# A four-stage network with two routers: the first router's slot arithmetic moved from VectorE to GpSimd

**Profiler page.** One profiled execution on the slowest core, in us unless ns is written; L12 is line 12 of the kernel. 1 busy time (PEld: TensorE's weight loads), 2 busy tenths in 40 slices (PEclk: granted clock), 3 DMA queues, 4 the chain that ended last, 5 costly groups with the idle time before them and its releaser, 6 DMA issues.

```text
span 723.4 us, 14401 instructions
## 1 busy us (share of the span) xinstructions
PE 590.4 (82%) x3728; PEld 528.1 (73%) x3729; DVE 493.7 (68%) x1707; ACT 253.8 (35%) x536; POOL 391.9 (54%) x399
## 2 busy tenths in 40 slices
PE   2799888897978687779999999999988799668840
PEld 2678777786878587667888897878877599668730
DVE  4899889888658475855767767668566677345635
ACT  2544324431335263443413414132230155235420
POOL 3123677757577777860222645516234577777760
PEclk9899999998869889989999999989998699979975
DMA  9430221133656568630214324101211366668959
GB/s 320 140 101 16 74 75 60 67 119 111 179 154 193 169 158 292 195 105 1 34 26 66 81 59 82 52 16 59 67 53 46 111 188 196 189 174 264 305 178 347
DMA packets 65271, 92.60 MB, mean 128 GB/s; under 512 B 9894, under 2 KB 49713, under 8 KB 65206
## 3 DMA queue, kind: packets, MB, share of 16 engines
q1 hardware_dynamic: 41688, 41.68, 19.9%
q0 software_dynamic: 18592, 40.18, 17.5%
q10 hardware_dynamic: 4928, 9.97, 4.5%
HBM read 47.35 MB, written 48.62 MB: 133 GB/s over the span
## 4 chain that ended last, share of the span: by engine, by line
PE 40%; DVE 16%; issue 14%; POOL 11%; DMA 8%; SPq 3%; ACT 2%; POOLq 0%; DVEq 0%; ACTq 0%
POOL slots L979 6%; PE ps L648 5%; PE ps L430 4%; PE ps L265 3%; PE ps L267 3%; PE ps L266 3%; DMA chosen<-work,DEST 3%; PE ps L409 3%; PE ps L495 3%; PE ps L508 3%; DMA work<-slots 2%; PE ps L509 2%; PE ps L510 2%; POOL chosen L1028 2%; DVE work L1165 2%
## 5 line engine op out<-in xcount | busy, mean ns | idle before, releaser
L979 POOL DMA_INDIRECT slots<-XNR,IDX x128 | 141.1, 1102 | 115.4 <-DVE IDX L1254 81.7
L1028 POOL DMA_INDIRECT chosen<-work,DEST x160 | 169.6, 1060 | 52.8 <-issue 38.6
L814 ACT ACTIVATE work<-ps,GW 128x256 f32<-128x256 f32 x160 | 67.2, 472 | 113.8 <-PE ps L511 60.8
L495 PE MATMUL ps<-con,work 128*128 128x128 f32 x320 | 55.3, 302 | 38.6 <-DMA work<-slots 20.5
L495 PEld LDWEIGHTS ps<-con,work 128*128 128x128 f32 x320 | 39.9, 155 | 45.1 <-issue 29.0
L409 PE MATMUL ps<-wout_s,work 128*128 128x256 f32 x256 | 64.6, 402 | 0.0
L508 PE MATMUL ps<-we_h,win_h 128*128 x160 | 51.4, 321 | 8.0 <-DVE win_l L1420 8.0
L409 PEld LDWEIGHTS ps<-wout_s,work 128*128 128x128 f32 x256 | 49.8, 204 | 6.8
L508 PE MATMUL ps<-we_h,XH 128*128 x160 | 51.0, 319 | 2.7 <-DVE XL L1420 2.7
L1408 DVE TENSOR_TENSOR IND<-BESIDE,EC 128x2 f32<-128x2 f32 x80 | 12.8, 160 | 59.0 <-DMA chosen<-work,DEST 56.9
L886 ACT ACTIVATE work<-ps 128x256 f32<-128x256 f32 x32 | 12.3, 384 | 110.6 <-PE ps L616 58.8
(11 more groups left out here) (181 smaller groups left out, 1628.4 us busy)
## 6 DMA issues: line engine op xcount, KB each, us to landing
work<-slots SPq DMA_DIRECT2D x160, 130.0 KB
work<-chosen ACTq DMA_DIRECT2D x8, 1024.0 KB
slots<-PAD SPq DMA_DIRECT2D x32, 130.0 KB
X<-chosen POOLq DMA_DIRECT2D x8, 512.0 KB, 5.9
out<-X SPq DMA_DIRECT2D x8, 512.0 KB
work<-chosen SPq DMA_DIRECT2D x4, 1024.0 KB, 8.9
X<-x SPq DMA_DIRECT2D x1, 3072.0 KB, 18.8
chosen<-work,DEST POOLq DMA_INDIRECT x160
```

Of the source, the lines that this page charges most:

```text
L495: last = pe.transpose(ET4[j][:, at:at + P], XR[:, 2 * j + v, c * P:(c + 1) * P], ident)
L814: act.mul(YO[:, s, :], GB[j % 2][:, v * D:(v + 1) * D], GW[:, s:s + 1]).then_inc(e_y, 1)
L979: pool.indirect_dma_start(out=slots[half], out_offset=bass.IndirectOffsetOnAxis(ap=IDX[parity][:, j:j + 1], axis=0), in_=XNR[parity][:, t, ...
L1028: pool.indirect_dma_start(out=chosen[half], out_offset=bass.IndirectOffsetOnAxis(ap=DEST[:, s:s + 1], axis=0), in_=YO[:, s, :], in_offset= ...
```

**Old kernel.**

| | before |
|---|---|
| median of 3 | 722.3 us |
| lowest, highest | 721.96, 725.43 us |
| the profiled execution | 725.35 us, span 723.4 us |
| TensorE matmul busy | 590.4 us (82%) |
| VectorE busy | 493.7 us (68%) |
| ScalarE busy | 253.8 us (35%) |
| GpSimd busy | 391.9 us (54%) |

**Task.**

```python
x = x + attn_a(layernorm(x))     # silu(x @ Win + b), decaying scan, @ Wout
x = x + ffn(layernorm(x))
x = x + attn_b(layernorm(x))
x = x + ffn(layernorm(x))

def ffn(x, Wg, bg, We, be):      # 8 experts, the best 2 of each token
    gate = softmax(x @ Wg + bg)
    vals, idx = top_k(gate, 2)
    gate_sparse = einsum('bsk,bske->bse', vals, one_hot(idx, 8))
    gate_sparse = gate_sparse / sum(gate_sparse)
    y = einsum('bsi,eoi->bseo', x, We) + be
    return einsum('bseo,bse->bso', y, gate_sparse)
```

**Change tried.** For the first router (`f == 0`) `route_slots` leaves VectorE. ScalarE copies the ranks from PSUM to a tile RANKS in SBUF (`ranks_copy`), and GpSimd computes the slots from it (`first_slots`) right ahead of the scatters of the same sequence; the sum over eight experts becomes three halving additions. The power of the next layer norm (`inv_std`) moves from behind the scatters and `we_low` to a place between the sixth and the seventh scatter, and `we_low` behind the eighth. For the last two sequences `first_slots` stands in `first_half`: once behind `route_inv_std`, once behind the eleventh pair of sends. The count of the second half's slots on VectorE moves two pairs later. The second router stays as it was.

```diff
@@ tensor: route_transposes
-                    pe.wait_ge(r_next, r)
+                    pe.wait_ge(r_next if f else r_copied, r)
@@ scalar
+            def ranks_copy(b):
+                act.wait_ge(r_rank, b + 1)
+                if after_first(b):
+                    act.wait_ge(r_next, b)
+                act.activation(RANKS[:, :], GB[3][:, 0:(T + 1) * NE], ACT.Copy).then_inc(r_copied, 1)
@@ scalar: a_body, behind inner(b + 1) and route_columns(b - 2)
+                if ranks:
+                    ranks_copy(b - 2)
@@ scalar: last_routing
+                elif after == 9 and f == 0:
+                    ranks_copy(B - 1)
@@ scalar: experts, behind the first two slot_high
+                if n == 0:
+                    ranks_copy(B - 2)
@@ gpsimd
+            def first_slots(b, parity):
+                r = b
+                wait_apart(pool, r_copied, r + 1)
+                if not isinstance(b, int) or b % HALF:
+                    wait_apart(pool, r_next, r)
+                elif r:
+                    pool.wait_ge(pad_idx, r // HALF)
+                else:
+                    pool.wait_ge(fills_v, 3)
+                pool.tensor_tensor(POS[:], RANKS[:, 0:T * NE].rearrange("p (t e) -> p t e", t=T),
+                                  NEXT[:, :].unsqueeze(1).to_broadcast([P, T, NE]), ALU.add).then_inc(r_pos, 1)
+                wait_apart(pool, r_pos, r + 1)
+                pool.tensor_tensor(NEXT[:, :], NEXT[:, :], RANKS[:, T * NE:(T + 1) * NE], ALU.add).then_inc(r_next, 1)
+                pool.tensor_tensor(PICK[:], MASK[:], POS[:].unsqueeze(2).to_broadcast([P, T, 2, NE]), ALU.mult).then_inc(r_pick, 1)
+                wait_apart(pool, r_pick, r + 1)
+                for i, w in enumerate((4, 2)):
+                    pool.tensor_tensor(PICK[:, :, :, 0:w], PICK[:, :, :, 0:w], PICK[:, :, :, w:2 * w], ALU.add).then_inc(r_half, 1)
+                    wait_apart(pool, r_half, r * 2 + i + 1)
+                pool.tensor_tensor(SLOT[:], PICK[:, :, :, 0], PICK[:, :, :, 1], ALU.add).then_inc(r_slot, 1)
+                wait_apart(pool, r_cols, r + 1)
+                pool.tensor_scalar(XNR[parity][:, :, R_W2], XNR[parity][:, :, R_DW], -0.5, 0.5, ALU.mult, ALU.add)
+                pool.tensor_copy(XNR[parity][:, :, R_E1], EI[:, :, 0])
+                wait_apart(pool, r_slot, r + 1)
+                pool.tensor_copy(IDX[parity][:, :], SLOT[:].rearrange("p t k -> p (t k)")).then_inc(r_idx, 1)
@@ gpsimd: a_body
                 if routed:
-                    scatter(b - 2, 0, parity)
-                we_low(b, parity)
+                    first_slots(b - 2, parity)
+                    scatter(b - 2, 0, parity, range(3))
                 if has3:
                     inv_std(b + 3, LN_A)
+                if routed:
+                    scatter(b - 2, 0, parity, range(3, T))
+                we_low(b, parity)
@@ gpsimd: first_half
                     route_inv_std(B - 1, f)
+                    first_slots(B - 2, 0)
                     scatter(B - 2, f, 0)
...
                         if after == 0:
+                            if f == 0:
+                                first_slots(B - 1, 1)
@@ vector: route_choice, ahead of writing GAP, EI and MASK
                     dve.wait_ge(r_cols, r)
+                    dve.wait_ge(r_idx, r)
@@ vector: a_body
-                if ranks:
-                    route_slots(b - 2, 0, parity)
@@ vector: last_routing
-                elif after == 10:
-                    route_slots(B - 1, f, 1)
+                counted = 10 if f else 12
+                if after == counted:
+                    if f:
+                        route_slots(B - 1, 1)
                     count_slots(2 * f + 1)
-                elif 11 <= after < 15:
-                    tile_table(2 * f + 1, (after - 11,))
+                elif counted < after <= counted + 4:
+                    tile_table(2 * f + 1, (after - counted - 1,))
@@ vector: experts
                 if n == 0:
                     route_moments(B - 1, 0)
-                    route_slots(B - 2, 0, 0)
```

More of the change, by code:

```diff
@@ L177, in build @@
         PAD = sb("PAD", [P, ROW])
+        RANKS = sb("RANKS", [P, (T + 1) * NE])
         USED_f, USED = sb("USED_f", [1, NE // 2]), sb("USED", [1, 4 * NE // 2], I32)
@@ L222, in build @@
             sem("r_" + n) for n in ("mask", "both", "cols", "rank", "pos", "next", "pick", "slot", "idx"))
+        r_copied, r_half = sem("r_copied"), sem("r_half")
         r_scattered = [sem("r_scattered0"), sem("r_scattered1")]
@@ L963, in route_inv_std, with scatter @@
                 pool.tensor_tensor(rrstd[:, :], rveps[:, :], minus_half[:, :], ALU.pow).then_inc(r_rs, 1)
-            def scatter(b, f, parity):
+            def first_slots(b, parity):
[22 more added lines that the diff above has]
+                pool.tensor_copy(IDX[parity][:, :], SLOT[:].rearrange("p t k -> p (t k)")).then_inc(r_idx, 1)
+            def scatter(b, f, parity, tiles=range(T)):
                 count = f * B + b + 1
@@ L971, in scatter @@
                 pool.wait_ge(r_cols, count)
-                for t in range(T):
+                for t in tiles:
                     scatter_tile(b, parity, t)
@@ L1233, in route_choice, with route_slots @@
                 dve.tensor_tensor(BOTH[:], MASK[:, :, 0, :], MASK[:, :, 1, :], ALU.add).then_inc(r_both, 1)
-            def route_slots(b, f, parity):
-                r = f * B + b
+            def route_slots(b, parity):
+                r = B + b
                 dve.wait_ge(r_rank, r + 1)
@@ L1240, in route_slots @@
                     dve.wait_ge(r_next, r)
-                elif r:
+                else:
                     dve.wait_ge(pad_idx, r // HALF)
@@ L1455, in last_routing @@
                     route_choice(B - 1, f)
-                elif after == 10:
-                    route_slots(B - 1, f, 1)
+                counted = 10 if f else 12
+                if after == counted:
+                    if f:
+                        route_slots(B - 1, 1)
                     count_slots(2 * f + 1)
-                elif 11 <= after < 15:
-                    tile_table(2 * f + 1, (after - 11,))
-                elif f == 0 and (after < 7 or after >= 15):
+                elif counted < after <= counted + 4:
+                    tile_table(2 * f + 1, (after - counted - 1,))
+                if after and f == 0 and (after < 7 or after >= 15):
                     trig_argument(after - 1 if after < 7 else after - 9)
@@ L1552, in b_body @@
                 if ranks:
-                    route_slots(b - 2, 1, parity)
+                    route_slots(b - 2, parity)
                 if has2:
@@ L1579, in b_body @@
                 if not has1:
-                    route_slots(b - 1, 1, 1 - parity)
+                    route_slots(b - 1, 1 - parity)
                 if has3:
```

**Estimate beforehand.** VectorE was taken to pace the first layer's loop, GpSimd to be full in the expert rounds; -5 + 2 + 6.6 = +3.6 us, about +3 after small waits, gave 725.2 us, range 718.5 to 730.0.

**Effect.** The edit cost 1.7% of the run time.

| | before | with the change |
|---|---|---|
| median | 723.87 us (4 runs) | 735.79 us (4 runs) |
| lowest, highest | 721.96, 726.25 us | 733.07, 740.43 us |
| the profiled execution, span | 725.35, 723.4 us | 733.07, 731.2 us |
| GpSimd busy, VectorE busy | 391.9, 493.7 us | 413.0, 490.5 us |

The ratio is 1.017, 95% interval 1.0105 to 1.0234: slower, by some 12 us.

What follows compares the result with a forecast made beforehand.

Steps and rivals of the forecast that it cites:

- The relief of VectorE: First layer's loop: taking the slots off VectorE saves 1.55 us in one body, about 1.1 in the next; four bodies, some 5 us.
- The price of the nine operations: GpSimd, per batch: 0.25 to 0.36 us each, with gaps about 3.3 us; the loop has roughly that to spare.
- The last two bodies: Loop's end: VectorE already waits 0.79 us for GpSimd's power; 3.3 us more before eight scatters gives back some 2 us.
- The expert rounds: GpSimd is full there; the last two batches' slots, 6.6 us, lie on the path to the last send.
- the chance on slower: Whole kernel: slower was given 0.42, same 0.43, faster 0.15.
- the strongest way to the other side: Small operations at half the estimate, scatters lose their slow first two: loop keeps 5 us, rounds pay 3; 718 to 720 us.

**Why the prediction was wrong.**

The cause of the measured loss: the nine small operations per sequence, which compute the slots, go to GpSimd, which has no room for them in the last two bodies of the first layer's loop and in the expert rounds, while in the bodies before them the relief of VectorE is eaten up. With GpSimd computing only sequences 0 to 3, in the four bodies in which VectorE has its full work, the kernel took 723.25 us beside 726.3 (ratio 0.9955, 0.9919 to 0.9992), against 735.79 beside 723.87 with all eight (1.017). With sequences 0 to 5 on GpSimd the ratio was 1.0065, with sequences 6 and 7 alone 1.007. The kernel with sequences 0 to 3 keeps the change's new order of GpSimd's other work, so that order is not the cause. Below, a sequence's moments are the mean and variance that the router's layer norm needs, and the time at which GpSimd takes them up serves as a mark: from the moments of sequence 0 to those of 5 is the loop up to its last two bodies, from 5 to 7 these two, and from 7 to the third moments of the layer behind the rounds the rounds.

**The relief of VectorE, forecast at -5 us: the loop up to its last two bodies gained nothing (+0.4 us).** The prediction counted the time of the slots on VectorE as won and took GpSimd's price in these bodies for hidden in idle time. This is the first step that failed, and the largest miss, 5.4 us. The runs showed two things in its place.

The first is a term that the sum did not have: VectorE's own work gets slower beside GpSimd's. VectorE's groups from 60 to 168 us (count, busy us, mean ns of one, idle before), before:

```profile
L1165 DVE TENSOR_TENSOR_SCAN work<-decay,work 128x512 f32<-128x512 f32 x20 | 23.9, 1214 | 0.0
L1171 DVE SCALAR_TENSOR_TENSOR work<-work,par 128x512 f32<-128x512 f32 x20 | 14.2, 733 | 0.0
L1193 DVE BATCH_NORM_STATS2 rstats<-X 128x6 f32<-128x256 f32 x24 | 8.4, 410 | 0.1
...
L1206 DVE TENSOR_SCALAR XNR<-X,rmv,rrstd 128x256 f32<-128x256 f32 x20 | 6.9, 408 | 0.0
...
L1152 DVE TENSOR_SCALAR XN<-X,mv,rstd 128x256 f32<-128x256 f32 x16 | 5.4, 402 | 0.0
...
L1247 DVE TENSOR_TENSOR PICK<-MASK,POS 128x64 f32<-128x64 bf16 x6 | 1.3, 221 | 0.0
L1249 DVE TENSOR_REDUCE SLOT<-PICK 128x8 f32<-128x64 f32 x6 | 1.3, 220 | 0.2
...
L1243 DVE TENSOR_TENSOR POS<-ps,NEXT 128x32 f32<-128x32 f32 x6 | 1.1, 186 | 3.5 <-PE ps L444 3.5
...
L1252 DVE COPY XNR<-EI 128x4 f32<-128x4 f32 x6 | 1.0, 166 | 0.0
L1254 DVE CAST IDX<-SLOT 128x8 uint32<-128x8 f32 x6 | 1.0, 164 | 0.0
L1246 DVE TENSOR_TENSOR NEXT<-NEXT,ps 128x8 f32<-128x8 f32 x6 | 1.0, 162 | 0.2
L1251 DVE TENSOR_SCALAR XNR<-XNR 128x4 f32<-128x4 f32 x6 | 1.0, 161 | 0.0
```

and with the change:

```profile
L1210 DVE TENSOR_TENSOR_SCAN work<-decay,work 128x512 f32<-128x512 f32 x20 | 26.6, 1349 | 0.0
L1216 DVE SCALAR_TENSOR_TENSOR work<-work,par 128x512 f32<-128x512 f32 x20 | 15.1, 776 | 0.0
L1238 DVE BATCH_NORM_STATS2 rstats<-X 128x6 f32<-128x256 f32 x24 | 8.4, 411 | 0.1
...
L1197 DVE TENSOR_SCALAR XN<-X,mv,rstd 128x256 f32<-128x256 f32 x16 | 7.4, 527 | 1.1 <-POOL rstd L970 1.1
L1251 DVE TENSOR_SCALAR XNR<-X,rmv,rrstd 128x256 f32<-128x256 f32 x20 | 7.2, 422 | 0.2 <-POOL rrstd L977 0.2
```

Scans, their products and the two normalisings take 5.9 us more (2.7 + 0.9 + 2.0 + 0.3); the moments' statistics, which read one tensor, take the same. The seven slot instructions that left VectorE (the last seven lines of before) had been busy for 7.7 us in this window, so most of the relief went into slower instructions. The Trainium skill, GPSIMD Engine Reference, section 1 (Specifications), says that GpSimd's interfaces to SBUF are shared with VectorE, with contention for VectorE instructions in a 2-port performance mode or with two SBUF inputs. This trace agrees for the scans and products, which read two tensors in SBUF and grew; the normalisings read one, and whether they run in such a mode no run here shows.

The second is that GpSimd's idle time did not suffice. In the kernel before, GpSimd waited for VectorE 2.65 to 4.35 us in each body between 85 and 132 us, once for the moments and once for the indices, as here:

```profile
109.23 0.23 POOL L961 TENSOR_SCALAR rveps<-rmv 128x4 f32<-128x4 f32 x1 [2.56 <-DVE rmv L1197]
...
112.28 1.72 POOL L979 DMA_INDIRECT slots<-XNR,IDX  x1 [1.69 <-DVE IDX L1254]
```

The nine operations took 4.3 to 6.2 us a sequence in the loop, and with the change GpSimd waited for no other engine longer than 0.4 us from 71 us to the end of its last low weights at 186.76 us. When GpSimd did the same nine operations on tiles that nobody reads and VectorE kept its slots, the moments of sequence 5 came 6.2 us later than before: the price was not hidden. How much of it is the two engines slowing each other and how much GpSimd's own pace was not separated by a run.

**The price of the nine operations, forecast at 3.3 us a sequence.** It is under 3 us where VectorE does not scan, and more beside its scans. GpSimd's timeline with the change, sequence 4 in the loop (5.6 us from the first to the end of the last) and sequence 5 behind the loop's scans (2.9 us):

```profile
153.72 0.99 POOL L988 TENSOR_TENSOR POS<-RANKS,NEXT 128x32 f32<-128x32 f32 x1
...
156.69 1.13 POOL L997 TENSOR_TENSOR SLOT<-PICK 128x8 f32<-128x8 f32 x1
...
159.13 0.18 POOL L1002 CAST IDX<-SLOT 128x8 uint32<-128x8 f32 x1
...
172.30 0.24 POOL L988 TENSOR_TENSOR POS<-RANKS,NEXT 128x32 f32<-128x32 f32 x1
...
174.15 0.20 POOL L997 TENSOR_TENSOR SLOT<-PICK 128x8 f32<-128x8 f32 x1
...
175.02 0.18 POOL L1002 CAST IDX<-SLOT 128x8 uint32<-128x8 f32 x1
```

The same addition of eight columns takes 1.13 and 0.20 us. The five sequences of the loop took 4.3 to 6.2 us each. The estimate came from rows in which VectorE was not scanning. Against it, the scatters were quicker by 12.0 us in all, since it was now the small operations that met the scans and not they: with the slots of sequence 4 back on VectorE, three of its scatters took 1.34 to 2.05 us beside scans and their products, with the change 0.96. The prediction had counted on that.

**The last two bodies, forecast at +2 us: they cost +6.3.** The steps from the moments of sequence 5 to 6 and to 7 went from 16.5 and 19.1 us to 20.2 and 21.7. In these bodies VectorE has less to do, but GpSimd worked through the first of them, 20.2 us, without a wait. The prediction saw that VectorE waits 0.79 us there for the reciprocal deviation that GpSimd computes (the power), and priced it too low: the wait became 6.70 us. It missed a second gate, the low parts of the last expert's weights, behind which the rounds open: they ended at 186.76 instead of 179.74 us. Bringing the power and these weights forward, with the same work, gave back nothing clear of noise (ratio 1.0134, 1.0093 to 1.0175): VectorE then waited 7.03 us for the landing of the scatters that still read its buffer. So GpSimd's queue is late there as a whole, not one result in it; with the slots of sequences 4 to 7 off GpSimd the two steps were 14.9 and 19.3 us. This is the second step that failed: the right wait, sized at under a third of what the bodies lost (2 of 6.3 us).

**The expert rounds, forecast at +6.6 us: +5.5.** This step held, in its mechanism too. GpSimd's queue was full there, and the two sequences' operations came on top (2.6 and 2.5 us): the first scatter came 4.30 us behind the last moments instead of 1.55, and ahead of the last sequence's scatters the queue was held up for 2.90 us instead of 0.30. That makes 5.4 of the 5.5 us. With the two sequences' slots back on VectorE the rounds took 153.8 us instead of 160.5.

The sum by the marks is +0.4 + 6.3 + 5.5 = +12.2 us, where the forecast was -5 + 2 + 6.6 = +3.6. The direction was right, the chance on slower too low and the range too short at its upper end. Of the strongest way to the other side, cheaper operations and scatters clear of the scans, the second half came true (12.0 us less), the first did not (2.5 to 2.9 us a sequence away from the scans, not half of 3.3), and the loop kept nothing of either.

**What to carry to other kernels.**

Before work is moved to another engine, its queue is to be read body by body, and at the ends most of all: in the middle of a loop the receiving engine may have room, while in the last bodies, where the relieved engine is no longer the slow one, added work delays what the next stage waits for (here 5.6 us of small operations made a body 3.7 us longer). Moving only the part that falls where the giver is the bound (here four of eight sequences) was the difference between 1.017 and 0.9955. And operations of two engines that get in each other's way are priced from rows in which both run.

**What the runs showed of the hardware.**

A mark in the middle of a trace and the end of the trace need not tell the same. Behind the third moments of the layer behind the rounds the two kernels do the same work, yet from there to the end the profiled execution of before took 382.5 us and that of the change 378.0. TensorE's granted clock over about the last 190 us, a mean over its two levels (1.2 and 2.4 GHz) as a share of the higher, was 0.83 and 0.85. The stretches (length, then busy time of PE, PEld, DVE, ACT, POOL, granted clock, DMA share, GB/s) of before, then of the change:

```profile
532.00:723.40 191.40, 132.28 (x952) 123.12 (x950) 107.27 (x425) 63.52 (x140) 110.88 (x111) 0.83 0.60 190
```

```profile
542.00:731.20 189.20, 131.14 (x960) 121.58 (x958) 108.42 (x429) 64.79 (x142) 111.30 (x112) 0.85 0.60 192
```

The clock does not explain it. At the same 0.85 in the last stretch, the kernel whose GpSimd did the nine operations without relief for VectorE took 378.6 us from the mark to the end, the one with the slots of sequences 6 and 7 back on VectorE 382.0, and the one with those of 4 to 7 back 382.9. Why the rests differ stays open. So a loss read at a mark (12.2 us here) need not be the difference of the two profiled spans (7.8 us). Over all runs the medians differ by 11.9 us: the profiled execution of the change was the fastest of its four, 2.7 us under their median, and that of before lay 1.5 us over its own.
